# Matrix exponentials of degree 11 in powers of a cube, five squarings instead of seven, and the squarings in another order

**Profiler page.** The page is one execution under the profiler, slowest core; times in us unless marked ns, Lnnn a source line. Parts: engine busy times, 40 slices in busy tenths (PEclk is TensorE's granted clock), DMA queues, the critical chain, the costliest instruction groups (busy, mean ns, idle before and its releaser), DMA issues.

```text
span 671.3 us, 15419 instructions
## 1 busy us (share of the span) xinstructions
PE 583.7 (87%) x4986; PEld 470.6 (70%) x4994; DVE 378.9 (56%) x1029; ACT 285.9 (43%) x694; POOL 178.2 (27%) x189
## 2 busy tenths in 40 slices
PE   4787988989888898989994999899999999996575
PEld 2555665757566666677783777789999999995453
DVE  7646877696968686867645322323332333234476
ACT  1134656465646555553530211334444444443341
POOL 6400315034335243223336300022222222222000
PEclk9797999999999999999997799999999999998699
DMA  9839999101010000001011600156777666773932
GB/s 276 277 115 346 349 349 346 42 1 45 1 38 5 21 21 12 34 1 45 1 44 60 253 8 0 41 182 197 207 218 206 221 202 221 206 225 101 268 104 81
DMA packets 65781, 90.14 MB, mean 134 GB/s; under 512 B 5936, under 2 KB 46864, under 8 KB 65616
## 3 DMA queue, kind: packets, MB, share of 16 engines
q1 hardware_dynamic: 60368, 75.54, 36.9%
q0 software_dynamic: 5376, 14.11, 5.9%
HBM read 51.40 MB, written 38.22 MB: 134 GB/s over the span
## 4 chain that ended last, share of the span: by engine, by line
PE 34%; issue 26%; DVE 15%; ACT 11%; POOL 7%; DMA 4%; SPq 2%; DVEq 0%; POOLq 0%; ACTq 0%
PE ps L605 10%; PE ps L770 9%; ACT arena L1085 8%; POOL eod L595 7%; DMA arena<-in_patches 2%; PE ps L725 2%; PE ps L718 2%; PE ps L711 1%; ACT arena L1121 1%; PE ps L651 1%; PE ps L672 1%; DVE ysum L1404 1%; DVE arena L1726 1%; DVE stats L1353 1%; DVE arena L1436 1%
## 5 line engine op out<-in xcount | busy, mean ns | idle before, releaser
L1085 ACT ACTIVATE arena<-ps 128x512 f32<-128x512 f32 (+4 forms) x312 | 136.6, 496 | 213.5 <-PE ps L778 48.5
L595 POOL DMA_INDIRECT eod<-arena,backi x48 | 46.5, 968 | 190.9 <-DVE arena L1656 190.9
L1010 PE MATMUL ps<-arena 128*128 128x128 f32 x768 | 93.8, 275 | 0.6 <-ACT arena L1085 0.6
L1019 PE MATMUL ps<-arena 128*128 x384 | 91.0, 379 | 0.0
L1010 PEld LDWEIGHTS ps<-arena 128*128 128x128 f32 x768 | 89.5, 192 | 0.9 <-ACT arena L1085 0.8
L605 PE MATMUL ps<-arena 128*72 128x256 f32 (+5 forms) x264 | 74.2, 433 | 14.7 <-DMA arena<-in_patches 13.1
L1265 ACT ACTIVATE arena<-ps,eb1T 128x128 f32<-128x128 f32 x192 | 54.7, 368 | 70.4 <-PE ps L1010 70.4
L770 PE MATMUL ps<-arena 128*128 128x256 f32 x304 | 71.6, 389 | 5.7 <-ACT arena L1085 4.8
L1656 DVE TENSOR_TENSOR arena<-ps,arena 128x256 f32<-128x256 f32 x48 | 20.4, 424 | 99.0 <-PE ps L1019 99.0
L1019 PEld LDWEIGHTS ps<-arena 128*128 128x128 f32 x384 | 69.1, 190 | 8.0
L605 PEld LDWEIGHTS ps<-arena 128*128 128x128 f32 (+1 forms) x264 | 46.0, 184 | 35.3 <-DMA arena<-in_patches 13.2
(11 more groups left out here) (196 smaller groups left out, 881.9 us busy)
## 6 DMA issues: line engine op xcount, KB each, us to landing
arena<-in_ew SPq DMA_DIRECT2D x56, 512.0 KB, 3.5
xg<-blank SPq DMA_DIRECT2D x21, 1088.0 KB, 12.9
arena<-xg SPq DMA_DIRECT2D x48, 136.0 KB, 2.9
arena<-eod SPq DMA_DIRECT2D x8, 512.0 KB
out<-arena SPq DMA_DIRECT2D x16, 128.0 KB
arena<-in_patches SPq DMA_DIRECT2D x1, 1296.0 KB
arena<-eod SPq DMA_DIRECT2D x8, 144.0 KB
arena<-in_eb SPq DMA_DIRECT2D x1, 1024.0 KB, 8.6
```

The source lines that it names most:

```text
L595: pool.indirect_dma_start(out=eod, out_offset=bass.IndirectOffsetOnAxis(ap=backi[:, t:t + 1], axis=0), in_=eo[t % 2], in_offset=None).then ...
L1010: last = pe.matmul(ps[:, 1 + p, m * 128:(m + 1) * 128], w1[p][:, k, m * 128:(m + 1) * 128], tokT[p][:, k, :], start=(k == 0), stop=(k == 1))
L1019: last = pe.matmul(ps[:, 4 + p, 0:D], hidT[p][:, k, :], w, start=(k == 0), stop=(k == 3))
L1085: return act.activation(o, i_, ACT.Copy)
```

**Starting point.**

| what | before |
|---|---|
| time, median of 3 (lowest to highest) | 672.96 us (671.74 to 672.98) |
| time of the profiled execution | 673.1 us |
| span of the profiled execution | 671.3 us |
| TensorE matmul busy | 583.7 us, 87% |
| VectorE busy | 378.9 us, 56% |
| ScalarE busy | 285.9 us, 43% |
| GpSimd busy | 178.2 us, 27% |
| mean granted TensorE clock | 0.965 |

**Reference program.**

```python
xn = (x - mu) * rsqrt(var + EPS) * ln_gamma + ln_beta
abel_out = gelu(xn @ abel_w + abel_b)
logits = xn @ moe_gate_w + moe_gate_b        # 8 experts, the best 2 are taken
...
moe_out = einsum('bsed,bse->bsd', expert_out, w_dense)
for i in range(3):
    moe_out = moe_out @ expm(gens[i])        # gens[i]: 256 x 256, gens = 0.5 (g - g.T)
gate = sigmoid(concat([abel_out, moe_out]) @ gc_w + gc_b)
return residual + abel_out * (1 - gate) + moe_out * gate
```

**Patch.** The exponential less the identity is now worked out as a polynomial of degree 11 in X, with X² and X³ formed first (three products each), and three levels, each one product by X³. The generators are scaled by four times less, and so there are two squarings fewer. The smaller matrices `B` (sums of X, X² and the identity) are made by VectorE and GpSimd in the last pair's rounds. Two of the five squarings are written out and stand between the steps of the last pair's chain; in the loop and ahead of it, a product of one generator alternates with the transposes of another. A copy of the last pair's transposed rows moves from VectorE to ScalarE. The experts' `w1` and `eb2` buffers move to the memory of X, XT and X2.

```diff
-    step(dve.tensor_scalar(expo[:, 1:2], expo[:, 0:1], -124, 1, ALU.add, ALU.max))
+    step(dve.tensor_scalar(expo[:, 1:2], expo[:, 0:1], -126, EARLY_SQUARINGS + 1, ALU.add, ALU.max))
+    step(dve.tensor_scalar(expo[:, 3:4], expo[:, 1:2], -EARLY_SQUARINGS, None, ALU.add))
...
+    def b_sum(j):                      # VectorE, last pair: j = 3 in round 1, 2 in round 2, 1 in round 3
+        if j == 3:
+            dve.wait_ge(s_power_cp, 3)
+        b = B[3 - j]
+        last = dve.scalar_tensor_tensor(out=fl(b), in0=fl(X), scalar=TIMES_X[j], in1=fl(X2), op0=ALU.mult, op1=ALU.add)
...
+    def x_and_half_square():           # VectorE, last pair, round 3
+        dve.wait_ge(s_power_cp, 6)
+        step(dve.scalar_tensor_tensor(out=fl(X2), in0=fl(X2), scalar=0.5, in1=fl(X), op0=ALU.mult, op1=ALU.add))
...
     # GpSimd
     for c in range(1, PAIRS):
         finish_rows(c)
+        if c == PAIRS - 2:
+            add_identity(2)
+            add_identity(1)
+            for g in range(3):
+                second_level(g)
...
     # VectorE, behind the last pair
     text_rows(c, 1)
     patch_rows(c, 3)
+    first_level(0)
     add_attention(c)
+    first_level(1)
+    first_level(2)
     both_norms(c)
+    for g in range(3):
+        exponential(g)
     pick_experts(c - 1, 0)
-    find_slots(c - 1, 0, 0, RANKS)
-    xn_out(c, 1)
-    ag_out(c, (1, 2, 3))
+    dve.wait_ge(s_e_ready, 3)
+    squared(1, 0)
+    dve.wait_ge(s_ag_mm, PAIRS)
+    find_slots(c - 1, 0, 7, BESIDE)
+    ag_out(c, (6, 7, 2))
+    squared(2, 1)
     pick_experts(c, 1)
-    find_slots(c, 1, 7, 0)
+    squared(3, 2)
+    dve.wait_ge(s_sq_ev, 3)
+    squared(4, 0)
+    find_slots(c, 1, 6, 0)
+    squared(5, 1)
...
     # TensorE, behind the last pair
     pe.wait_ge(s_ag_ev, PAIRS)
-    horner(2, range(3), (5, 6, 7))
-    horner(1, range(3), (5, 6, 7))
-
-    pe.wait_ge(s_y_ev, 2 * PAIRS - 1)
+    for g in range(3):
+        level(2, g, 5 + g, s_q2_ready)
+    for g in range(3):
+        level(1, g, 4 + g, s_q1_ready)
+    pe.wait_ge(s_y_ev, 2 * PAIRS)
+    flip(0, s_e_ready, 1)
+    flip(1, s_e_ready, 2)
     turn_xn(PAIRS - 1, lp, 1)
     pe.wait_ge(s_slots_ready, PAIRS - 1)
-    ranks(PAIRS - 2, 0, RANKS)
-    pe.wait_ge(s_y_ev, 2 * PAIRS)
-    abel_and_gate(PAIRS - 1, (1, 2, 3))
-    pe.wait_ge(s_ld_eb1, 16)
-    pe.transpose(ps[:, 4, 0:4 * E], eb1s[:], ident[0:4 * E, 0:4 * E]).then_inc(s_eb1_tr, 1)
-    pe.wait_ge(s_hr_ev, 3 * (TERMS - 1))
-    ranks(PAIRS - 1, 7, 0)
-    pe.wait_ge(s_ag_ev, PAIRS + 1)
-    pe.wait_ge(s_eb1_cp, 1)
-    for g in range(3):
-        turn(3 + g, EX[:, g]).then_inc(s_sqT_mm, 1)
-    pe.wait_ge(s_slots_ready, PAIRS)
-    squarings = pe.value_load(expo[0:1, 1:2], min_val=1, max_val=126)
+    square(0, 1)
+    flip(2, s_e_ready, 3)
+    abel_and_gate(PAIRS - 1, (6, 7, 2), None, PAIRS - 2)
+    square(1, 2)
+    flip(0, s_sq_ev, 1)
+    pe.wait_ge(s_ag_ev, PAIRS + 1)
+    square(2, 3)
+    flip(1, s_sq_ev, 2)
+    square(0, 4)
+    ranks(PAIRS - 1, 6, 0)
+    pe.wait_ge(s_ld_eb1, 16)
+    pe.transpose(ps[:, 7, 0:4 * E], eb1s[:], ident[0:4 * E, 0:4 * E]).then_inc(s_eb1_tr, 1)
+    flip(2, s_sq_ev, 3)
+    square(1, 5)
+    flip(0, s_sq_ev, 4)
+    square(2, 6)
+    flip(1, s_sq_ev, 5)
+    squarings = pe.value_load(expo[0:1, 3:4], min_val=1, max_val=126)
     with pe.Fori(0, squarings) as i:
-        for g in range(3):
-            pe.wait_ge(s_sqT_cp, 3 * i + 3)
-            product(g, EXT[:, g], EX[:, g]).then_inc(s_sq_mm, 1)
-        for g in range(3):
-            pe.wait_ge(s_sq_ev, 3 * i + g + 1)
-            turn(3 + g, EX[:, g]).then_inc(s_sqT_mm, 1)
+        square(0, 3 * i + 7)
+        flip(2, s_sq_ev, 3 * i + 6)
+        square(1, 3 * i + 8)
+        flip(0, s_sq_ev, 3 * i + 7)
+        square(2, 3 * i + 9)
+        flip(1, s_sq_ev, 3 * i + 8)
```

More of the change, by code:

```diff
@@ L51 @@
 LAST = NB // 2 - 1
[L52 to L55, removed]
+OVER = (None, 336.0, 990.0)
+TIMES_X = (None, 5.0, 8.0, 11.0)
+TIMES_I = (None, 20.0, 56.0, 110.0)
+EARLY_SQUARINGS = 2
 class Chain:
@@ L121, in early_fusion_program @@
         lat = take(2 * TP).rearrange("p (c n) -> p c n", c=2)
[L122 to L125, removed]
+        qT, kT, Vt, Vp = [], [], [], []
+        for _ in range(2):
+            qT.append(take(2 * TP).rearrange("p (g n) -> p g n", g=2))
+            kT.append([take(2 * TP).rearrange("p (g n) -> p g n", g=2) for _ in range(2)])
+            Vt.append(take(2 * VROW).rearrange("p (b n) -> p b n", b=2))
+            Vp.append(take(VROW))
+            if not _:
+                free_last = top[0]
         Pt = [take(8 * STEP).rearrange("p (i n) -> p i n", i=4) for _ in range(2)]
@@ L168, in early_fusion_program @@
         XT = take(3 * 2 * D).rearrange("p (g k n) -> p g k n", g=3, k=2)
-        EX = take(3 * 2 * D).rearrange("p (g k n) -> p g k n", g=3, k=2)
+        X2 = take(3 * 2 * D).rearrange("p (g k n) -> p g k n", g=3, k=2)
         assert top[0] <= FC * (D + NB * NPATCH)
-        top[0] = FC * (D + NB * NPATCH)
+        b_at = top[0]
+        B = [take(3 * 2 * D).rearrange("p (g k n) -> p g k n", g=3, k=2) for _ in range(3)]
+        EX = B[0]
+        assert top[0] <= free_last
         EXT = take(3 * 2 * D).rearrange("p (g k n) -> p g k n", g=3, k=2)
@@ L176, in early_fusion_program @@
         tokT = [take(D).rearrange("p (c n) -> p c n", c=2) for _ in range(2)]
-        w1 = [take(2 * HID).rearrange("p (k n) -> p k n", k=2) for _ in range(2)]
         hidT = [take(HID).rearrange("p (c n) -> p c n", c=4) for _ in range(2)]
         eo = [take(D) for _ in range(2)]
-        eb2 = take(E * D).rearrange("p (e n) -> p e n", e=E)
         junk = take(D)
         assert top[0] <= pt_end
+        top[0] = 0
+        eb2 = take(E * D).rearrange("p (e n) -> p e n", e=E)
+        w1 = [take(2 * HID).rearrange("p (k n) -> p k n", k=2) for _ in range(2)]
+        assert top[0] <= b_at
         top[0] = 0
@@ L313, in early_fusion_program @@
         s_x_scaled = sem("x_scaled")
-        s_ident2_clear = sem("ident2_clear")
-        s_hr_mm = sem("hr_mm")
-        s_hr_ev = sem("hr_ev")
+        s_power_mm = sem("power_mm")
+        s_power_cp = sem("power_cp")
+        s_b_sum = sem("b_sum")
+        s_b_ready = sem("b_ready")
+        s_level_mm = sem("level_mm")
+        s_l3_cp = sem("l3_cp")
+        s_q2_ready = sem("q2_ready")
+        s_q1_ready = sem("q1_ready")
+        s_e_ready = sem("e_ready")
         s_sq_mm = sem("sq_mm")
@@ L558, in _, with add_identity, second_level @@
             pool.wait_ge(s_ld_attn, 16 * 13)
[L559 to L565, removed]
+            for j in (2, 1):
+                step(pool.tensor_scalar(kident[:, j - 1, :], ident[:], TIMES_I[j], None, ALU.mult))
+            def add_identity(j):
+                pool.wait_ge(s_b_sum, 4 - j)
+                for g in range(3):
+                    at = b_at + 1536 * (3 - j) + 512 * g
+                    blocks = arena[:, at:at + 768].rearrange("p (k n) -> p k n", k=2)[:, :, 0:128]
+                    last = pool.tensor_tensor(blocks, blocks, kident[:, j - 1, :].unsqueeze(1).to_broadcast([128, 2, 128]),
+                                              ALU.add)
+                last.then_inc(s_b_ready, 1)
+            def second_level(g):
+                pool.wait_ge(s_l3_cp, g + 1)
+                pool.wait_ge(s_b_ready, 1)
+                pool.tensor_tensor(B[1][:, g], B[1][:, g], B[0][:, g], ALU.add).then_inc(s_q2_ready, 1)
             def first_norm(a):
@@ L780, in turn, with square_x, cube_x, level @@
                 return last
-            def horner(k, groups, banks):
-                d = TERMS - 1 - k
+            def square_x(groups, banks):
                 for g, bank in zip(groups, banks):
[L786 to L791, removed]
+                    product(bank, XT[:, g], X[:, g]).then_inc(s_power_mm, 1)
+            def cube_x(g, bank):
+                pe.wait_ge(s_power_cp, (1, 2, 3)[g])
+                product(bank, X2[:, g], XT[:, g]).then_inc(s_power_mm, 1)
+            def level(j, g, bank, ready):
+                pe.wait_ge(ready, 1 if j == 3 else g + 1)
+                product(bank, XT[:, g], B[3 - j][:, g]).then_inc(s_level_mm, 1)
             def turn_y_texts(p, bank):
@@ L811, in before_texts @@
                     else:
-                        pe.wait_ge(s_x_scaled, 2)
-                        horner(5, (0, 1), (6, 7))
+                        pe.wait_ge(s_x_scaled, 1)
+                        square_x((0, 1), (6, 7))
                     if at > 1:
@@ L824, in before_texts @@
                 if k == 2 and last:
-                    pe.wait_ge(s_hr_ev, 3)
-                    horner(4, (0, 1), (6, 7))
+                    pe.wait_ge(s_power_cp, 4)
+                    cube_x(1, 6)
+                    cube_x(2, 7)
                 if k == 3 and not last:
@@ L831, in before_texts @@
                 if k == 3 and last:
-                    pe.wait_ge(s_hr_ev, 6)
-                    horner(3, (0, 1), (6, 7))
```

(148 more changed lines are left out.)

16 lines of the change are left out of this document (9 added, 7 removed).

**Outcome.** The edit saved 4.4% of the run time.

| | before | after |
|---|---|---|
| time, median (lowest to highest) | 672.35 us (670.86 to 672.98) | 641.93 us (641.86 to 644.16) |
| time of the profiled execution | 673.1 us | 644.16 us |
| its span | 671.3 us | 642.3 us |
| TensorE matmul busy | 583.7 us | 564.5 us |
| VectorE busy | 378.9 us | 383.3 us |

The ratio is 0.9555 (95% interval 0.9533 to 0.9576): 30.4 us less. The profiled execution of the kernel after was its slowest by 2.2 us; its mean granted clock was 0.967, that of the other three 0.970.

A forecast was written before the change was run, and what follows sets the result against it. The squaring rounds, alone on TensorE, were taken to bound the stage: loop start about 379.5, three rounds of 7.2 to 401 instead of 429.4, 28 us less; with friction 672.96 - 27.5 = 645.5 us, range 638 to 652.

The forecast's parts named there:

- friction: Allowance on the whole sum: the loop's end 28 us sooner was taken as 27.5 us off the kernel's time.
- These rounds set the stage's end.: Seven squaring rounds between the last pair's routing and the expert tiles: nothing else runs there, so they end it at 429.4.
- A round costs the 7.05 of work: Squaring rounds in staggered order: evacuations are covered by another generator's product, so 7.05 us of TensorE work instead of 7.57.
- The copy starts some 3 us late, the levels end near 357.5.: Last pair's chain: two VectorE passes of about 2.0 us delay the copy at 334.17; level sums add 1 us.
- The gate at full clock, ranks, a wait for GpSimd's rows: Levels' end to loop: two rounds 14.1, gate 2.9 at most, ranks and transposes 2, wait 1.5 to 3; start 379.5.
- 2.9 at most: Gate's matmul after the levels: at full clock about half of 4.80 us, which ran at granted clock 0.67.
- The squarings should hold the clock up; that is in the sum only for the gate.: Between 354 and 374 the threaded squarings keep TensorE's clock up; only the gate's matmul was priced for it.
- The way to end slower: TensorE at half clock from around 358, five rounds' 35 us cost 35 more: about 680 us; slower given 0.03.

**Why the prediction held, and where its terms were off.**

The forecast was 645.5 us, within 638 to 652; it measured 641.93. The main cause of the measured 30.4 us is that the squarings, which had stood alone between the last pair's routing and the experts, are fewer, two of them run inside that routing chain, and each is shorter. With two more squarings the kernel took 654.73 us, so fewer rounds give 12.8 us. With no squaring inside the chain it took 654.12 us, so the threading gives 12.2. With only the loop's three rounds in the old order it took 646.25 us, so the order gives 4.3 there. These three don't simply add, since each is measured in the presence of the others, and against them stands a chain that reaches the squarings later: by 6.9 us in the trace, by 4.0 to 4.2 in the traces of three other kernels that have the same instructions up to there.

The mechanism was right, and that the sum came so near was in part luck. The forecast took 27.5 us off; in the trace the added identity behind the squarings came 27.4 us sooner. But four misses cancel in that: the levels (the products by X³) ended 3.2 later than forecast, the chain behind them was 1.9 shorter, the loop 0.3 shorter, and 0.9 had been added for friction. What is left to 641.93 lies outside the forecast's path: 1.6 us behind the squarings, 1.4 between the profiled executions and the medians, 0.6 because the kernel before measured 672.35 instead of 672.96.

- **"These rounds set the stage's end."** Right. The added identity moved from 429.47 to 402.06, 27.4 us, and with two rounds put back it moved 12.95 of them back.
- **"A round costs the 7.05 of work", 7.2 in the sum.** The mechanism was right, the size of a steady round too high: it took 6.50. I had added the 5.45 of three products and the 1.60 of three groups of transposes. But neighbouring rows overlap: a product that starts at 386.06 and lasts 1.89 ends behind 387.79, where the next transposes start. Start to start a product took 1.73 and a group of transposes 0.44, and 3 x 2.17 = 6.50. The sum for the loop came out near all the same, 21.3 us from its first product (380.78) to the added identity against 21.6. For two pieces were missing from it: the first round took 0.95 more than the steady step, with TensorE waiting 0.73 for VectorE, and 0.8 lie between the last transposes and the added identity.
- **"The copy starts some 3 us late, the levels end near 357.5."** The copy started 3.9 us late (338.03 instead of 334.17), and the levels ended at 360.7, 6.9 us later than before instead of 3.6. In this trace it is the term that was most off. I had counted VectorE's passes (1.75 each, not 2.0) and not what the wait does to TensorE. It idled 3.62 us, and until about 348.5 ran at half clock: the gate's matmuls took 4.71 us. In the traces of three other kernels, whose instructions are the same up to there, the clock came back sooner; with only the loop's order put back, for one, it was at full behind the same 3.62 us of idling by 343. There the gate's matmuls took 2.95, and the levels ended at 357.9 to 358.1, half a microsecond off the forecast. With the two passes put behind the copy, the wait was 0.67 us and the levels started at 345.02, 2.4 us sooner than in that kernel and 5.1 sooner than in the trace of the kernel after. The kernel took 640.76 us, 1.2 less and not clear of noise: TensorE then waited 2.86 us for GpSimd's rows, with the clock partly at half behind it.
- **"The gate at full clock, ranks, a wait for GpSimd's rows": 22 us from the levels' end to the loop.** It took 20.1 (360.7 to 380.8). Two rounds at 6.50 instead of 7.05 explain 1.1 of the 1.9; the wait for the rows was 1.38, and the 22 holds 3 for it. The gate's two groups of matmuls took 1.95 and 1.09 us, 3.04 in all, at a granted clock of 1.00. The forecast's "2.9 at most" didn't follow from its own row: 4.80 at a granted clock of 0.67 makes 3.2.
- **"The squarings should hold the clock up; that is in the sum only for the gate."** Right in kind. The sum held more of it than it said, since it priced the two rounds, the ranks and the transposes at full clock too. In the kernel before, the twelve transposes ahead of the loop took 2.80 us and the first three products 7.32, where at full clock they take 1.60 and 5.45. Without a squaring in the chain the granted clock fell to 0.53 there; seven useless matmuls in the same waits brought 654.12 us down to 648.07. The clock is about half of what the threading gives.
- **The way to end slower**, TensorE at half clock through all five rounds for 35 us more, didn't come: from 360 to 380 the granted clock was 1.00.

The twelve transposes in the kernel before (timeline):

```profile
371.13 2.80 PE L778 MATMUL ps<-ident,arena 128*128 128x128 f32 x12
```

On the clock, the Trainium skill's page "TensorE: Matmul & The Clock Gate", Part 1, says that the array runs at 1.2 or 2.4 GHz by how busy it has been recently. The traces agree, 3.78 us against 1.89 for the same product, and the run with useless matmuls shows that work which nobody reads counts too.

Part of the copy's delay, 2.2 us at most, is probably a wait between VectorE and GpSimd. In the kernel after (timeline):

```profile
330.57 2.53 DVE L1528 TENSOR_TENSOR gap<-best 128x3 f32<-128x3 f32 x1
...
330.99 2.09 POOL L586 TENSOR_TENSOR arena<-arena,kident 128x256 f32<-128x256 f32 x3
```

This operation on 3 columns took 0.34 us at the same place before the change. Now GpSimd adds identities at that moment, and it ends when these do (333.10 and 333.08). The Trainium skill's page "SBUF — State Buffer", section "Who interferes with whom", says that a VectorE instruction with two SBUF inputs contends with a GpSimd instruction that reads SBUF. This row agrees: both of its inputs lie in SBUF. The forecast had no price for it. No run takes GpSimd's work away from that moment, so that the copy would start sooner without it is not shown.

**What to carry to other kernels.**

A serial stage that leaves TensorE busy is cheapest inside a chain that leaves it waiting: here 13 us of products and transposes cost nothing there, roughly half because they covered waits and half because they kept the clock up. Price a round from start to start of equal instructions in the trace, not by adding the lengths of merged groups, and add what entering and leaving the loop cost. And when passes are put ahead of a copy that TensorE waits for, price the clock that its idling may cost beside the passes themselves; then ask which engine's queue is the next to be late. Compare positions behind such an idling over more than one execution: here the same instructions took 8.7 us in one and 11.5 in another.

**What the runs showed of the hardware that was not expected.**

- Seven useless matmuls of 512 columns made a kernel 6.1 us faster by medians (654.12 to 648.07 us, on two chips). The gate's first eight matmuls behind them took 2.05 us instead of 3.71, and eight transposes 1.09 instead of 1.97.
- In the profiled execution of that kernel the clock fell all the same for one product (3.57 us at 372.28), though TensorE's longest wait in the 12 us before it was 0.96. What let it fall there stays open.
- The same idling did not have the same price each time. Behind 3.62 us of it the twelve matmuls of the gate took 4.71 us in one execution and 2.95 in another, and in the kernel with two more squarings 5.11 us behind only 2.79. What sets how long the clock stays down is open.
- A VectorE operation on 128x3 elements took 2.53 us instead of 0.34 while GpSimd added 256-column blocks. It ended within 0.02 us of the last of them, so its row probably holds a wait as well as its work.
